# Order of a GNN kernel's first phase: node product before or after the edge aggregation

## The diff under test

The load queue sends x and the first weight groups ahead of the edge features; the indices move to ScalarE's queue. The first node product runs before the edge sums. One-hots of dst are written as bf16 by VectorE and widened to fp32 by ScalarE. The edge sums go to one bank, the counts to the tail of bank 7, and the turning of the counts, the edge product and the aggregation stand later in layer 0. The biases are split and their rows sent by GpSimd. There are 78 warm-up matmuls instead of 42.

```diff
@@ -28,7 +28,7 @@
 NG = NH1 // ZG
 Z_BANKS, T_BANKS = (6, 7, 0), (4, 5, 6)
 EPS = 1e-5
-WARM, REST = 42, 24
+WARM, REST = 78, 24
 SCALE = DH0 ** -0.5
 SLOPE = 0.2
 MASKED = -1e30
@@ -203,7 +203,7 @@
         ft_ones = sem("ft_ones")
         identb_ready, a_parts_zero = sem("identb_ready"), sem("a_parts_zero")
         dve_step = sem("dve_step")
-        onehot_f, onehot_b = sem("onehot_f"), sem("onehot_b")
+        onehot_d, onehot_f, onehot_b = sem("onehot_d"), sem("onehot_f"), sem("onehot_b")
         bias_split = sem("bias_split")
         ef_psum, count_psum, vlr_psum = sem("ef_psum"), sem("count_psum"), sem("vlr_psum")
         mix_ready = sem("mix_ready")
@@ -262,26 +262,15 @@
                     sp.wait_ge(lo_ready, 2 * (g - SLOTS) + 2)
                 sp.dma_start(ring[:, g % SLOTS, :, :], wstream[g]).then_inc(in_slot[g % SLOTS], 16)
 
-            sp.dma_start(idx_sb[:], idx).then_inc(in_idx, 16)
+            sp.dma_start(x_sb[:], x).then_inc(in_x, 16)
+            for g in range(G_N):
+                load(g)
             for i in range(4):
                 es = slice(EF_LOADS[i], EF_LOADS[i + 1])
                 sp.dma_start(ef_sb[:, es, :], ef[:, es, :]).then_inc(in_ef[i], 16)
-                if i == 0:
-                    sp.dma_start(x_sb[:], x).then_inc(in_x, 16)
-                if i == 2:
-                    load(0)
-            for g in range(1, G_N):
-                load(g)
-            sp.wait_ge(bias_split, 1)
-            r = 0
-            for i, rows in enumerate(((L + 1) * C, (L + 1) * C, L * C)):
-
-                for p in range(3):
-                    sp.dma_start(brow[32 * i + p:32 * i + p + 1, 0:rows * 128].rearrange("o (r n) -> o r n", n=128),
-                                 bias_p[r:r + rows, p, :]).then_inc(in_brow[i], 16)
-                r += rows
+            load(G_N)
             sp.dma_start(we_sb[:], we).then_inc(in_we, 16)
-            for g in range(G_N, GROUPS):
+            for g in range(G_N + 1, GROUPS):
                 load(g)
             for i in range(wo_slots):
                 sp.wait_ge(lo_ready, 2 * (GROUPS - SLOTS + i) + 2)
@@ -309,6 +298,23 @@
             pool.wait_ge(consts, 3)
             nc.gpsimd.tensor_copy(identb[:], ident[:]).then_inc(identb_ready, 1)
 
+            pool.wait_ge(in_bias, 16)
+            nc.gpsimd.tensor_copy(bias_p[:, 0, :], bias_sb[:]).then_inc(bias_split, 1)
+            pool.wait_ge(bias_split, 1)
+            nc.gpsimd.tensor_tensor(bias_r[:, 0, :], bias_sb[:], bias_p[:, 0, :], ALU.subtract).then_inc(bias_split, 1)
+            pool.wait_ge(bias_split, 2)
+            nc.gpsimd.tensor_copy(bias_p[:, 1, :], bias_r[:, 0, :]).then_inc(bias_split, 1)
+            pool.wait_ge(bias_split, 3)
+            nc.gpsimd.tensor_tensor(bias_p[:, 2, :], bias_r[:, 0, :], bias_p[:, 1, :], ALU.subtract).then_inc(bias_split, 1)
+            pool.wait_ge(bias_split, 4)
+            r = 0
+            for i, rows in enumerate(((L + 1) * C, (L + 1) * C, L * C)):
+
+                for p in range(3):
+                    pool.dma_start(brow[32 * i + p:32 * i + p + 1, 0:rows * 128].rearrange("o (r n) -> o r n", n=128),
+                                   bias_p[r:r + rows, p, :]).then_inc(in_brow[i], 16)
+                r += rows
+
             def attention_constants():
 
                 pool.wait_ge(in_small, 16)
@@ -414,6 +420,8 @@
                                       nodes[:, c * 128:(c + 1) * 128], ident[:])
                 mm.then_inc(nodesT_psum, 1)
 
+            ef_bank = banks[6]
+
             def edge_features(js):
 
                 for j in js:
@@ -421,8 +429,8 @@
                         pe.wait_ge(onehot_f, EF_LOADS.index(j) + 1)
                         pe.wait_ge(in_ef[EF_LOADS.index(j)], 16)
                     for k in range(2):
-                        mm = pe.matmul(banks[k][:, 0:128], ef_sb[:, j, k * 128:(k + 1) * 128],
-                                       oh_dst[:, j, :], start=j == 0, stop=j == ET - 1)
+                        mm = pe.matmul(ef_bank[:, k * 128:(k + 1) * 128], ef_sb[:, j, k * 128:(k + 1) * 128],
+                                       oh_dst[:, j, :], start=j == 0 and k == 0, stop=j == ET - 1 and k == 1)
                 return mm
 
             def nodes_shift(ver):
@@ -447,16 +455,16 @@
 
                 passes_hi(0, 0)
                 passes_hi(1, 0)
-                if ver == 0:
-                    turn_counts()
-                    nodes_shift(0)
                 passes_lo(0, 0)
                 passes_lo(1, 0)
                 passes_hi(0, 1)
-                passes_lo(0, 1)
                 if ver == 0:
-                    edges_product()
-                passes_hi(1, 1)
+                    passes_hi(1, 1)
+                    nodes_shift(0)
+                    passes_lo(0, 1)
+                else:
+                    passes_lo(0, 1)
+                    passes_hi(1, 1)
                 nodes_turn(ver, 0)
                 passes_lo(1, 1)
@@ -509,31 +517,38 @@
                 products(bank, j, [aggT_hi[:, k, :] for k in ks], [aggT_lo[:, k, :] for k in ks],
                          (agg_lo_ready, 2 * l + part + 1), stop=part == 1)
 
-            edge_features(range(0, ET // 2))
             pe.wait_ge(consts, 3)
             xhat_turn(0)
+            nodes_product(0, 0)
+            edge_features(range(0, ET // 2))
+            nodes_turn(0, 1)
+
             edge_features(range(ET // 2, ET - 4))
-
-            pe.wait_ge(onehot_b, 2)
+            pe.wait_ge(onehot_b, 1)
             for j in range(ET):
-                mm = pe.matmul(banks[6][:, 0:128], oh_srcb[:, j, :], oh_dstb[:, j, :], start=j == 0, stop=j == ET - 1)
+                mm = pe.matmul(banks[7][:, 384:512], oh_srcb[:, j, :], oh_dstb[:, j, :], start=j == 0, stop=j == ET - 1)
             mm.then_inc(count_psum, 1)
             edge_features(range(ET - 4, ET)).then_inc(ef_psum, 1)
-            nodes_product(0, 0)
 
             for l in range(L):
                 j0 = J_N + J_L * l
                 h0, h1 = banks[0], banks[1]
-                if l == 0:
-                    pe.wait_ge(ef_ready, 1)
                 bias(h0, "1", l * D, start=True)
                 bias(h1, "1", l * D + HF, start=True)
                 nodes_job(h0, l, j0, 0)
-                nodes_turn(l, 1)
-                aggregate(l, 0)
-                aggregate(l, 1)
-                nodes_job(h1, l, j0 + 1, 0)
-                nodes_job(h0, l, j0 + 2, 1)
+                if l == 0:
+                    turn_counts()
+                    nodes_job(h1, l, j0 + 1, 0)
+                    edges_product()
+                    nodes_job(h0, l, j0 + 2, 1)
+                    aggregate(l, 0)
+                    aggregate(l, 1)
+                else:
+                    nodes_turn(l, 1)
+                    aggregate(l, 0)
+                    aggregate(l, 1)
+                    nodes_job(h1, l, j0 + 1, 0)
+                    nodes_job(h0, l, j0 + 2, 1)
                 nodes_job(h1, l, j0 + 3, 1)
                 for half in range(2):
                     bank = banks[half]
@@ -725,6 +740,7 @@
         @block.scalar
         def _(act):
             act.dma_start(bias_sb[:], biases).then_inc(in_bias, 16)
+            act.dma_start(idx_sb[:], idx).then_inc(in_idx, 16)
             act.dma_start(small[:], small_in).then_inc(in_small, 16)
 
             def std_of(n):
@@ -772,26 +788,37 @@
             act.wait_ge(consts, 3)
 
             nc.scalar.activation(spare[:], eps[:], ACT.Sqrt)
-            act.wait_ge(onehot_f, 4)
+            def onehots_wide(i):
+                act.wait_ge(onehot_d, i + 1)
+                js = slice(EF_LOADS[i], EF_LOADS[i + 1])
+                nc.scalar.copy(oh_dst[:, js, :], oh_dstb[:, js, :]).then_inc(onehot_f, 1)
+
             std_of(0)
-            nc.scalar.copy(oh_dstb[:], oh_dst[:]).then_inc(onehot_b, 1)
-            turned_relus(0)
+            turned_relu(0, 0, None, hT_hi, hT_hi_ready)
             high(0)
+            turned_relu(0, 0, None, hT, hT_ready)
             high(1)
+            turned_relu(0, 1, None, hT, hT_ready)
+            act.wait_ge(hT_ready, C)
+            nc.scalar.copy(hT_hi[:, HC:C, :], hT[:, HC:C, :]).then_inc(hT_hi_ready, HC)
+            onehots_wide(0)
+            high(2)
+            onehots_wide(1)
+            high(3)
+            onehots_wide(2)
+            onehots_wide(3)
+            nodesT_high(0, 0)
+            nodesT_high(0, 1)
+            high(J_N)
+            high(J_N + 1)
             act.wait_ge(ef_psum, 1)
-            for k in range(2):
-                ins = nc.scalar.copy(ef_sumT[:, k, :], banks[k][:, 0:128])
-            ins.then_inc(ef_ready, 1)
-            high(2)
-            high(3)
-            high(J_N)
-            nodesT_high(0, 0)
-            high(J_N + 1)
+            nc.scalar.copy(ef_sumT[:], banks[6][:, 0:DE].rearrange("p (k n) -> p k n", n=128)).then_inc(ef_ready, 1)
             act.wait_ge(in_small, 16)
             for l in range(L):
```

(67 more changed lines are left out.)

## What the kernel has to compute

```python
h = relu(layernorm(x))
nodes = h @ Wn.T + bn                         # the first node product
edge_proj = edge_features @ We.T + be
for l in range(3):
    msgs = nodes[src] + nodes[dst] + edge_proj
    agg = segment_sum(msgs, dst)              # done as matmuls with one-hots and counts
    h = concatenate([nodes, agg]) @ W1[l].T + b1[l]
    h = relu(layernorm(h) * g[l] + b[l])
    nodes = h @ W2[l].T + b2[l] + nodes
# then self-attention over the 128 nodes, and a graph-attention layer with 12 heads
```

## Where the time went without the edit

| | |
|---|---|
| timed runs | 173.84 and 174.74 us, median 174.29 us |
| profiled execution, its own time | 171.65 us |
| its span in the profile | 169.9 us |
| busy: PE, DVE, ACT, POOL | 156.6 (92%), 142.8 (84%), 109.1 (64%), 35.6 us (21%) |
| mean granted TensorE clock | 0.982 |
| edge-feature matmuls, line 424 | 64 instructions, 9.5 us busy |
| GpSimd's aggT_lo, line 338 | 6 instructions, mean 1926 ns |
| TensorE's waits for w_lo at line 380 | 1.4 us |

### Its profile

The page is one execution under the profiler, slowest core; times in us unless marked ns, Lnnn a source line. Parts: engine busy times, 40 slices in busy tenths (PEclk is TensorE's granted clock), DMA queues, the critical chain, the costliest instruction groups (busy, mean ns, idle before and its releaser), DMA issues.

```text
span 169.9 us, 2713 instructions
## 1 busy us (share of the span) xinstructions
PE 156.6 (92%) x1017; PEld 139.5 (82%) x1017; DVE 142.8 (84%) x218; ACT 109.1 (64%) x181; POOL 35.6 (21%) x35
## 2 busy tenths in 40 slices
PE   7899999999885999999999989998999999979990
PEld 7899898998574699968899968887989969966780
DVE  3785698999899999988999988999687977573984
ACT  3059625885672188769488769485595987427870
POOL 4000000099999107100007000070000000000013
PEclk9999999999999699999999999999999999999996
DMA  4999999999999468893878790049800000000002
GB/s 102 336 423 374 354 425 430 421 416 428 423 423 408 143 232 323 293 421 110 299 267 310 284 403 30 0 104 255 191 12 0 2 4 0 0 0 4 0 0 93
DMA packets 5826, 37.13 MB, mean 219 GB/s; under 512 B 1044, under 2 KB 1622, under 8 KB 2390
## 3 DMA queue, kind: packets, MB, share of 16 engines
q1 hardware_dynamic: 5593, 36.77, 58.7%
q10 hardware_dynamic: 221, 0.20, 0.4%
HBM read 36.52 MB, written 0.39 MB: 217 GB/s over the span
## 4 chain that ended last, share of the span: by engine, by line
PE 67%; DVE 20%; ACT 4%; issue 4%; DMA 3%; SPq 0%; DVEq 0%; ACTq 0%
PE bank L380 14%; PE bank L377 13%; PE bank L386 12%; DVE w_lo L985 8%; PE bank L424 5%; DMA shared<-ef 3%; DVE xhat L946 3%; DVE aggT_lo L992 2%; PE bank L367 2%; PE bank L610 2%; PE bank L606 2%; PE bank L614 2%; PE bank L407 2%; PE bank L502 2%; DVE stats L936 1%
## 5 line engine op out<-in xcount | busy, mean ns | idle before, releaser
L985 DVE TENSOR_TENSOR w_lo<-ring,w_hi 128x1152 fp32r<-128x1152 f32 x52 | 78.1, 1536 | 3.3 <-ACT w_hi L769 3.1
L769 ACT CAST w_hi<-ring 128x1152 fp32r<-128x1152 f32 x52 | 58.9, 1158 | 11.0 <-PE bank L386 6.8
L338 POOL TENSOR_TENSOR aggT_lo<-xhat,aggT_hi 128x384 fp32r<-128x384 f32 x6 | 11.4, 1926 | 61.9 <-ACT aggT_hi L761 61.9
L380 PE MATMUL bank<-w_lo,aggT_hi 128*128 128x384 f32 x84 | 20.2, 349 | 1.5 <-DVE w_lo L985 1.4
L386 PE MATMUL bank<-w_hi,aggT_lo 128*128 128x384 f32 x84 | 19.6, 350 | 1.6 <-DVE aggT_lo L992 1.6
L377 PE MATMUL bank<-w_hi,aggT_hi 128*128 128x384 f32 x84 | 20.4, 351 | 0.0
L380 PEld LDWEIGHTS bank<-w_lo,aggT_hi 128*128 128x128 f32 x84 | 15.0, 192 | 3.5 <-DVE w_lo L985 3.5
L377 PE MATMUL bank<-w_hi,nodesT_hi 128*128 128x384 f32 x72 | 17.8, 355 | 0.0
L380 PE MATMUL bank<-w_lo,nodesT_hi 128*128 128x384 f32 x72 | 16.7, 339 | 0.8 <-DVE w_lo L985 0.8
L386 PEld LDWEIGHTS bank<-w_hi,aggT_lo 128*128 128x128 f32 x84 | 14.8, 191 | 2.5 <-DVE aggT_lo L992 2.2
L386 PE MATMUL bank<-w_hi,nodesT_lo 128*128 128x384 f32 x72 | 16.4, 335 | 0.0
(11 more groups left out here) (152 smaller groups left out, 240.7 us busy)
## 6 DMA issues: line engine op xcount, KB each, us to landing
ring<-wstream SPq DMA_DIRECT2D x26, 1152.0 KB, 9.9
ring<-wo SPq DMA_DIRECT2D x1, 2304.0 KB, 14.1
shared<-ef SPq DMA_DIRECT2D x4, 512.0 KB, 7.5
we_sb<-we SPq DMA_DIRECT2D x1, 768.0 KB, 6.9
x_sb<-x SPq DMA_DIRECT2D x1, 384.0 KB, 6.3
out<-ring SPq DMA_DIRECT2D x3, 128.0 KB, 1.7
small<-small_in ACTq DMA_DIRECT2D x1, 161.0 KB, 5.4
brow<-bias_p SPq DMA_DIRECT2D x6, 6.0 KB
```

Source lines behind the costliest of these rows:

```text
L338: nc.gpsimd.tensor_tensor(aggT_lo[:, cs, :], agg[:, cs, :], aggT_hi[:, cs, :].bitcast(F32), ALU.subtract).then_inc(agg_lo_ready, 1)
L380: pe.matmul(bank[:, 0:HF], his[i], w_lo[:, js, i, :], start=False, stop=False)
L769: nc.scalar.copy(w_hi[:, j % JSLOTS, :, :], ring[:, g % SLOTS, part * JU:(part + 1) * JU, :]).then_inc(hi_ready, 1)
L985: V.tensor_tensor(w_lo[:, j % JSLOTS, :, :], ring[:, g % SLOTS, part * JU:(part + 1) * JU, :], w_hi[:, j % JSLOTS, :, :].bitcast(F32), ALU ...
```

## Forecast, written ahead of the run

The prediction took the tensor engine as the limit up to the first aggregate product. Terms +3.5, -1.7, +4 and -1.2 sum to +4.6 us on 174.3, giving 179.0 us, range 175.3 to 182.5.

## On the chip

The kernel now needs 5.7% more time.

The changed kernel is slower: 1.0566 times the time of the kernel before, 95% interval 1.0509 to 1.0622. Its median over 11 runs is 184.20 us (180.75 to 186.00), that of the kernel before over 10 runs 173.53 us (170.63 to 174.99). The ratio leaves disturbed runs out and the medians do not, so the two do not match exactly.

What follows compares the result with a forecast made beforehand.

Steps and rivals of the forecast that it cites:

- x and the first weight group set the start, useful work starts near 10 us: +3.5: Kernel start: work waits for x and first weights, landing about 8 us; useful work near 10 instead of 6.5, +3.5 us.
- 1.7 us of slow start of the edge matmuls comes back: Edge sums, now behind the node product: the first 32 matmuls' slow start (5.57 us before) goes, -1.7 us.
- The node product runs into its producers, some 11 us for 7 us of matmuls: +4: First node product: subtractions, one-hot writes and casts before it take some 11 us for 7 us of matmuls, +4 us.
- The waits for w_lo in layer 0 go: -1.2: Layer 0: VectorE is two subtractions ahead, so TensorE's waits for w_lo go, -1.2 us.
- GpSimd's aggT_lo may add up to 1 us: GpSimd's aggT_lo has one node job instead of three to hide behind; up to 1 us more, outside the sum.
- 78 warm-up matmuls at 0.11 us end near 9.9 us, earlier if the clock rises: Kernel start on TensorE: 78 warm-up matmuls at 0.11 us each last to near 9.9 us, less if the clock rises.
- The strongest way to the other side: weights ready and producers keeping up, 172.5 us: Front part: first weights ready by 8 us, producers keep up, only removed waits count: 172.5 us; chance of faster 0.08.

Runs made afterwards that it cites:

- the kernel with lighter producers: Changed kernel with indices loaded first, one-hots and widening casts later, w_lo computed for one block of three, 22 gap-filling matmuls: 175.09 us median.

## Afterwards

### Why the prediction was wrong in size and right in direction

The kernel became slower by 5.7% (interval 5.1 to 6.2%), and the span grew by 9.2 us, from 169.9 to 179.1. The prediction said slower, by 4.6 us, at 179.0 us with at most 182.5; the median came at 184.2 us. This growth lies ahead of the first product with the aggregate, which moved from 36.42 to 45.62 us; the rest of the kernel takes 133.5 us in both profiles, 133.1 us in the old order with no spell at a low clock. The forecast growth of 4.6 us is half of it. Two of its terms failed: the start of TensorE's work was taken at 3.5 us and cost 7.0, and 1.2 us of waits in layer 0 were to go and did not.

The main cause is that TensorE was already full from 6.52 us on, with edge sums that needed only the indices and the edge features, and the change put in their place a product whose operands are late and come at their producers' pace. Of the 9.2 us, 4.15 are the late load of the indices and 5.05 the new order (with the biases and the other parts of the change, of which the bias part was run alone). The 9.2 us are also this sum: +5.01 us because TensorE's real work starts at 11.53 instead of 6.52 us; +1.96 us because the transposes and the wait for the first w_hi take 2.61 us where the transposes alone took 0.65; +4.07 us because the node product takes 11.07 us for 7.0 us of matmuls (twelve groups of three at 0.52 us, 0.43 us of biases and 0.33 us of a transpose); -1.84 us because the first half of the edge matmuls takes 3.73 instead of 5.57 us. Point by point:

- **x and the first weight group set the start, useful work starts near 10 us: +3.5.** This is the main step that failed: +5.01 and +1.96, together 7.0 us, came in its place. It priced the weights and forgot the indices. Their 16 KB load had moved to ScalarE's queue, and it was issued at 1.38 us, after x and in the midst of the first two weight groups; it took 6.7 us to land instead of 2.0 us. VectorE's program takes the indices before it takes x, so it sat idle until 8.08 us while x was in memory by about 4 us (with the statistics ahead of the wait, they started at 4.19 us). The weights were never waited for in this stretch. With the indices first in the sync queue again, or with x's statistics ahead of the wait for them, the first product with the aggregate came at 41.47 and 41.35 us instead of 45.62: 4.2 us of the 9.2 are this one wait, shown twice in two ways. With the indices first the node product started at 9.99 us; less the 0.65 us of transposes that is 9.34 us, +2.8 us against 6.52, so without the late load the forecast +3.5 would have been somewhat too high. The Trainium skill, page "DMA: Bandwidth & Descriptors", section "Issuing engines are not separate DMA queues", says that transfers of all issuing engines run on the same 16 DMA engines and interleave; the trace agrees that another queue is no private path, with 6.7 us to land beside 2.0 us.

- **1.7 us of slow start of the edge matmuls comes back.** Right: 5.57 us for 32 matmuls before, 3.73 us after, 1.84 us back. It does not take the new order: in the old one, with the bias part alone, 16 of them took 2.02 us from 9.55 us on.

- **The node product runs into its producers, some 11 us for 7 us of matmuls: +4.** Right in mechanism, and the size came: 11.07 us. That it came so close is in part luck, as the prediction counted six one-hot writes where VectorE's program has twelve there (three times four, 0.73 us each time), and gave no sum for the 11. With x's statistics ahead of the wait for the indices the product had the full clock from 9 to 17 us and took 11.06 us; with the indices first it had 0.82 and 0.75 of it in the two halves of that stretch and took 11.08 us. So the producers set it and not TensorE. With the one-hot work moved out it took 10.64 us: the last w_lo was then ready 0.90 us before TensorE, at a clock of 0.50 from 12 to 14 us, came to it. With a third of the w_lo work and the clock held up besides it took 8.89 us.

- **The waits for w_lo in layer 0 go: -1.2.** It failed. After the change they are 0.88, 0.78 and 1.30 us, ahead of 48.91, 62.27 and 66.71 us. In the old order at full clock, with the bias part alone, the same three are 0.23, 0.76 and 1.30 us. So two stayed and one grew by 0.65 us. In the profile before, the last is only 0.41 us, as TensorE came late to it at a low clock:

```profile
57.09 1.20 PE L380 MATMUL bank<-w_lo,aggT_hi 128*128 128x384 f32 x3 [0.41 <-DVE w_lo L985]
```

  The one that grew has its reason in the order. The aggregate was now computed two node jobs later, and the next w_hi cast stands behind the aggregate's own cast in ScalarE's program: it started at 45.93 us, and its w_lo was done at 48.87 us.

- **GpSimd's aggT_lo may add up to 1 us.** TensorE did not wait for it there; the wait ahead of the aggregate's job was one of 0.36 us in its weight loads, for aggT_hi.

- **78 warm-up matmuls at 0.11 us end near 9.9 us, earlier if the clock rises.** They ended at 7.27 us, so the clock did rise: 78 more, in the kernel with 156, took 4.56 us, 0.058 us each. TensorE was idle behind them, and the granted clock was 0.50 from 12 to 18 us. This looks like a large part of the loss and was not. With 156 warm-up matmuls, up to the transposes, only 0.24 us came back at the first product with the aggregate, though the clock fell to 0.50 again from 16 to 18 us; and the node product that had the full clock throughout was no shorter. The Trainium skill, page "TensorE: Matmul & The Clock Gate", section "What's actually happening", has the clock at 2.4 GHz when the array was busy and at 1.2 GHz after idleness; the trace agrees, with no matmul from 7.27 to 11.53 us and 0.50 behind it.

- **The strongest way to the other side: weights ready and producers keeping up, 172.5 us.** The weights were ready, the producers did not keep up. Even with the indices first, the one-hot work moved and two thirds of the w_lo work left out, the kernel took 1.0249 times the time of the kernel before (1.0195 to 1.0302).

The bias part alone, in the old order, measured 1.0086 (1.0050 to 1.0123) and moved the first aggregate product by 0.57 us; it is a minor term there, its own cause was not isolated, and what it costs in the new order was not measured. That the order itself costs is shown by what is left once the indices are no longer late: 5.05 us at the first product with the aggregate, and 1.0412 times the time (1.0199 to 1.0624). The same four terms make it up: +1.21, +1.61, +4.08 and -1.84 us.

### What to carry to other kernels

Before moving work ahead, list every operand of it down to the smallest load and the place of each in its engine's program: a 16 KB load issued among the large ones held VectorE until 8.08 us. An engine that is busy wall to wall has nothing to gain from another order of the same work; ask instead what the old filler covered, as here the edge sums covered the casts, subtractions and one-hots of the product that followed. Judge the idle stretch by what ends it: where the producers set the pace, a slow TensorE clock costs next to nothing, and once they are lighter it costs again (up to 0.9 us here).

### What the runs showed of the hardware

- The same 16 KB load landed 2.0 us after its issue as the first one of the sync queue, and 6.7 us after it from ScalarE's queue, issued 0.65 us later while x and two groups of 1152 KB were under way.
- A spell at 1.2 GHz can come in a stretch that an edit does not touch. Behind layer 0 the profiled kernel with the indices first had 0.57 of full clock from 62 to 70 us, the changed kernel 1.00 there; the stretch from the first aggregate product to the end took 136.3 and 133.5 us. The longer rest hid 2.8 of the 4.15 us that the edit had won in front, so a gain is better read at a point of the timeline ahead of such a spell. It varies between executions of one kernel: with the indices first and the one-hots later, four had mean granted clocks of 0.999, 0.997, 0.977 and 0.965 and spans of 174.0, 173.7, 175.9 and 177.1 us. TensorE was as little busy ahead of it, from 54 to 62 us, in the kernel with lighter producers (4.91 us) as in the one with the indices first (4.94 us), and the former had no spell. What decides whether it comes was not found.
- The record of the granted clock reads 1.00 in the first microseconds, though 42 matmuls on ones took 4.66 us there, 0.11 us each, and 78 took 6.00 us. In the kernel before, the trace counts six or seven matmuls in each microsecond from 7 to 10 us and ten or eleven from 10 to 14 us, with 1.00 throughout. The durations show the slow start, the record does not.
